# Splitting one elementwise addition between GpSimd and VectorE in a Fourier stage

## The chip, the cores and the metric

The kernel runs on one core of one Trainium2 chip. The metric is the time of one execution on the device in microseconds: the median of several executions. The kernel before takes 2247.1 us (three runs, 2241.24 to 2248.04).

## The reference

Two layers work on x of 8 batches, 32 channels, 128 x 128 pixels in fp32. Each adds to x a convolution of the group-normed x. The first layer's convolution is a spectral one. The second is a block with attention over the channels; its first operations are

```
x = x + _L1_conv_ref(_gn(x), ...)        # _gn: mean and variance over channel groups, here gn2
xn = _inorm(xa, norm1_w, norm1_b)        # per image
X = jnp.fft.rfft2(x, norm='forward')     # in each spectral convolution; only low modes are kept
```

The stage that is changed computes g = x1 * scale + shift (the group norm as one scale and one shift for each group of 4 columns), stores g, sums the squares of each image, and takes the truncated two-dimensional Fourier transform of each of the 256 images (8 batches x 32 channels).

## The kernel before, in words

The program is a row of stages. In each, every engine runs its own list of instructions in order, and the lists are tied by semaphores written by hand. A stage ends with a barrier of all engines.

The stage of the change ("s4" in the tile names) handles one channel, that is 8 images, at a time: a tile of 128 rows x 1024 columns. There are 32 such steps, two per pass of the loops (u is 0 or 1), and two buffers each for the input `xin`, the normed images `g` and the row transforms `rf`.

- SyncE loads `xin[u]` (L920) once the scaling of that buffer's last step is done.
- GpSimd waits for the load, for the store of the step two before (`stored`), for its square (`squared`) and for its row transforms (`row_ps[1]`). Then it multiplies by `gn2_scale` into `g[u]` (L933) and adds `gn2_shift` in place (L938).
- TensorE does, in one turn, the row transforms of the next step (`rows`, L871: 8 products of 128 x 128, four for each half h into its own bank), then the column transforms of the present one (`forward_cols`, L884: 128 small matmuls, four at a time on strips of 32 columns). Half h of the row transforms also waits until the last step's bank h has been copied out (`row_sb[h]`).
- ScalarE issues the store of `g` (L968), copies the row transforms of half 0 out of their bank (L895 to L897), squares all of `g` (L975) and copies the column transforms of half 0 (L961, L962).
- VectorE sums the squares (L1001), copies the row transforms of half 1 (L895 to L897) and the column transforms of half 1 (L961, L962).

The helper `now(s, i, u)` gives a semaphore and the count for this step; `prev` and `prev2` give those of the step before and of two before. Names: `copy_rows` and `copy_cols` are the two copying helpers, `turn` is one pass over both u.

Of the kernel before, what the change touches and what calls it, by code (L numbers as in the profile page):

```python
# [7 lines left out]
ALU = mybir.AluOpType  # L8
# [3 lines left out]
B, T, N = 8, 32, 128  # L12
NH = 32
P = 128
# [8 lines left out]
GRP = 4  # L23
# [148 lines left out]
def begins(s):  # L172
    return START.get((s[0] if isinstance(s, list) else s).name, 0)


def at(s, u):
    return s[u] if isinstance(s, list) else s


def now(s, i, u, by=1):  # L180

    return at(s, u), (by * (i + 1) if isinstance(s, list) else by * (2 * i + u + 1)) + begins(s)
# [19 lines left out]
def build(nc, x, w_all, consts, cat, weights, wat, out):  # L202
# [11 lines left out]
    def sem(name, n=None, starts=0):  # L214
        if n is not None:
            return [sem(f"{name}{i}", None, starts) for i in range(n)]
        s = nc.alloc_semaphore(name)
        in_stage.append(s)
        if starts:
            START[s.name] = starts  # L220
            pending.append(s)
        return s
# [28 lines left out]
    with whole:  # L251
        def keep(name, cols):
            return whole.enter_context(nc.sbuf_tensor(name, [P, cols], F32))
# [447 lines left out]
        with ExitStack() as st:  # L701
            def sb(name, cols):
                return st.enter_context(nc.sbuf_tensor(name, [P, cols], F32))
            gn2_scale, gn2_shift = keep("gn2_scale", B * 32), keep("gn2_shift", B * 32)
# [9 lines left out]
            squared, summed, sqsummed = (sem("s3_" + n, None, 1) for n in ("squared", "summed", "sqsummed"))  # L714
# [184 lines left out]
        with ExitStack() as st:  # L899
            def sb(name, cols):  # L900
                return st.enter_context(nc.sbuf_tensor(name, [P, cols], F32))
            xin = [sb(f"s4_x{u}", CW) for u in range(2)]
            g = [sb(f"s4_g{u}", CW) for u in range(2)]
            sq = sb("s4_sq", CW)
            rf = [sb(f"s4_rowft{u}", CH * 2 * N)[:, :].rearrange("w (n r) -> w n r", n=CH) for u in range(2)]
            x_in, scaled, stored = sem("s4_x_in", 2), sem("s4_scaled", 2, 1), sem("s4_stored", 2, 16)
            g_ready, squared, reduced = sem("s4_g_ready"), sem("s4_squared", 2, 1), sem("s4_reduced", None, 1)
            row_ps, col_ps = ([sem(f"s4_{n}{h}_", 2, s) for h in range(2)] for n, s in (("row_ps", 1), ("col_ps", 1)))
            row_sb = sem("s4_row_sb", 2, 1)
            col_sb = sem("s4_col_sb", 2, 1)  # L910
            small_in = sem("s4_small_in")

            with nc.Block() as block:
                @block.sync
                def _(sp):
                    sp.dma_start(small[:, :], weights[:, 0:wat["q_r"][0]]).then_inc(small_in, 16)
                    with sp.Fori(0, NT) as i:
                        for u in range(2):
                            sp.wait_ge(*prev2(scaled, i, u))
                            sp.dma_start(xin[u][:, :], laid_channel(x1_d, 2 * i + u)).then_inc(x_in[u], 16)  # L920
                    sp.wait_ge(small_in, 16)

                @block.gpsimd
                def _(pool):
                    free_all(pool)
                    with pool.Fori(0, NT) as i:
                        for u in range(2):
                            gv = g[u][:, :].rearrange("y (m j) -> y m j", j=GRP)
                            pool.wait_ge(*now(x_in, i, u, 16))
                            pool.wait_ge(*prev2(stored, i, u, 16))  # L930
                            pool.wait_ge(*prev2(squared, i, u))
                            pool.wait_ge(*prev2(row_ps[1], i, u))
                            nc.gpsimd.tensor_tensor(gv, xin[u][:, :].rearrange("y (m j) -> y m j", j=GRP),  # L933
                                                    gn2_scale[:, :].unsqueeze(2).broadcast_to([P, B * 32, GRP]), ALU.mult
                                                    ).then_inc(scaled[u], 1)
                            pool.wait_ge(*now(scaled, i, u))
                            sh = gn2_shift[:, :].unsqueeze(2).broadcast_to([P, B * 32, GRP])
                            nc.gpsimd.tensor_tensor(gv, gv, sh, ALU.add).then_inc(g_ready, 1)  # L938

                @block.tensor  # L940
                def _(pe):
                    def rows(i, u):
                        pe.wait_ge(*now(g_ready, i, u))
                        for h in range(2):
                            forward_rows(pe, i, u, h, g[u], row_ps, row_sb)

                    def turn(i, last):
                        for u in range(2):
                            if not (last and u):
                                rows(i + u, 1 - u)  # L950
                            for h in range(2):
                                forward_cols(pe, i, u, h, rf[u], row_sb, col_ps, col_sb)
                    rows(0, 0)
                    with pe.Fori(0, NT - 1) as i:
                        turn(i, False)
                    turn(NT - 1, True)

                def copy_cols(eng, op, i, u, h):
                    eng.wait_ge(*now(col_ps[h], i, u))
                    v = ps[4 + h][:, 0:8 * MF].rearrange("r (n a f) -> r a n f", n=4, a=2)  # L960
                    op(images(spec_u[:, :], i, u, 4 * h, 4 * h + 4), v[:, 0])  # L961
                    op(images(spec_v[:, :], i, u, 4 * h, 4 * h + 4), v[:, 1]).then_inc(col_sb[h], 1)  # L962

                @block.scalar
                def _(act):
                    def store(i, u):
                        act.wait_ge(*now(g_ready, i, u))
                        act.dma_start(channel_of(g_d, 2 * i + u), g[u][:, :]).then_inc(stored[u], 16)  # L968

                    def rows(i, u):  # L970
                        copy_rows(act, nc.scalar.copy, nc.scalar.mul, i, u, 0, rf[u], row_ps, row_sb, col_ps)

                    def square(i, u):
                        act.wait_ge(*prev(reduced, i, u))
                        nc.scalar.activation(sq[:, :], g[u][:, :], ACT.Square).then_inc(squared[u], 1)  # L975

                    def turn(i, last):
                        for u in range(2):
                            if not (last and u):
                                store(i + u, 1 - u)  # L980
                                rows(i + u, 1 - u)
                                square(i + u, 1 - u)
                            copy_cols(act, nc.scalar.copy, i, u, 0)
                    store(0, 0)
                    rows(0, 0)
                    square(0, 0)
                    with act.Fori(0, NT - 1) as i:
                        turn(i, False)
                    turn(NT - 1, True)
                    for u in range(2):  # L990
                        act.wait_ge(stored[u], done(stored, NT, 16))

                @block.vector
                def _(dve):
                    def rows(i, u):
                        copy_rows(dve, nc.vector.tensor_copy, nc.vector.tensor_scalar_mul, i, u, 1, rf[u], row_ps, row_sb, col_ps)

                    def turn(i, last):
                        for u in range(2):
                            dve.wait_ge(*now(squared, i, u))  # L1000
                            nc.vector.tensor_reduce(per_image(img_sumsq[:, :], i, u), sq[:, :].rearrange("y (n w) -> y n w", n=CH), AX.X,  # L1001
                                                    ALU.add).then_inc(reduced, 1)
                            if not (last and u):
                                rows(i + u, 1 - u)
                            copy_cols(dve, nc.vector.tensor_copy, i, u, 1)
                    rows(0, 0)
                    with dve.Fori(0, NT - 1) as i:
                        turn(i, False)
                    turn(NT - 1, True)
# [671 lines left out]
        with ExitStack() as st:  # L1681
# [3 lines left out]
            y = [scratch[:, (2 + u) * CW:(3 + u) * CW] for u in range(2)]  # L1685
# [10 lines left out]
            squared, reduced = sem("s9_squared"), sem("s9_reduced", None, 1)  # L1696
# [140 lines left out]
        with ExitStack() as st:  # L1837
# [24 lines left out]
            squared, reduced, zeroed = lsem("squared"), lsem("reduced", None, 1), lsem("zeroed")  # L1862
# [413 lines left out]
```

## Time and profile before

| | us |
|---|---|
| median of three runs | 2247.1 |
| the profiled execution | 2256.62 |
| its span, first to last instruction | 2254.7 |
| GpSimd busy, whole span | 568.7 (25%) |
| TensorE matmul busy, whole span | 1656.0 (73%) |
| VectorE busy, whole span | 1368.2 (61%) |

The stage stands between about 712 us (first load of x) and 856 us. In the rows, PE is the matmul side of TensorE and PEld its weight loads, DVE is VectorE, ACT ScalarE, POOL GpSimd, SP SyncE; ACTq and SPq are the sequencers that issue DMAs. A timeline row merges instructions of one line that follow each other: start, length, engine, line, operation, output and inputs, count, and in brackets the idle time before it with what ended it. Lengths of neighbouring instructions on one engine overlap a little, so a cadence is read from start to start.

### The profile page before, as it was taken

To read this page: it belongs to the slowest core of one execution; us is meant where nothing else is said; L and a number is where in the kernel's file an instruction comes from. 1 tells how busy PE (TensorE), PEld (TensorE's weight loads), DVE (VectorE), ACT (ScalarE), POOL (GpSimd) and SP (SyncE) were. 2 spreads that over 40 slices of the span, in tenths; PEclk is the share of its full clock that TensorE was granted. 3 is DMA by queue.
4 is the path that set the end of the run, shared out by engine and by line. 5 is a ranking of instruction groups with operands and counts; after the bars stand their busy time and mean duration, and the time that the engine had idled before them with its cause. 6 is when DMAs were issued, how large, how long until landed. Compare 5 with 4: busy or idle time off the path is not lost. (4 is left out here: it accounts for less than half of the span.)

```text
span 2254.7 us, 103957 instructions
## 1 busy us (share of the span) xinstructions
PE 1656.0 (73%) x42998; PEld 1396.9 (62%) x42998; DVE 1368.2 (61%) x2735; ACT 1066.0 (47%) x2333; POOL 568.7 (25%) x626
## 2 busy tenths in 40 slices
PE   6794444445884992571599999998898499994776
PEld 1794444444884991561366666677686499994665
DVE  3463545444885775796544444454454688885888
ACT  4342445543442662793244444433444355552655
POOL 0364000000002990000243443302010255551110
PEclk9897776887997996796699999999999699997999
DMA  8696999996994882000000000020838233333998
GB/s 321 195 278 164 332 325 321 327 325 227 363 363 164 259 245 105 2 0 26 15 0 0 0 0 0 1 68 28 228 104 238 85 130 130 130 121 122 383 369 327
DMA packets 176805, 384.55 MB, mean 171 GB/s; under 512 B 14176, under 2 KB 100448, under 8 KB 176352
## 3 DMA queue, kind: packets, MB, share of 16 engines
q1 hardware_dynamic: 111200, 274.42, 37.4%
q10 hardware_dynamic: 60928, 92.42, 12.2%
q0 software_dynamic: 4608, 16.78, 1.9%
q8 instruction: 44, 0.72, 0.1%
q14 instruction: 25, 0.20, 0.0%
HBM read 261.54 MB, written 122.03 MB: 170 GB/s over the span
## 5 line engine op out<-in xcount | busy, mean ns | idle before, releaser
L1433 DVE COPY s_hx<-bank 128x512 f32<-128x512 f32 x264 | 170.0, 685 | 197.8 <-PE bank L1381 197.8
L622 PE MATMUL bank<-s_mov,s_w 128*32 128x32 f32 x8320 | 142.7, 241 | 193.1 <-DMA s_w<-in_w 158.2
L622 PEld LDWEIGHTS bank<-s_mov,s_w 128*32 128x32 f32 x8320 | 130.8, 137 | 205.0 <-DMA s_w<-in_w 196.4
L1433 ACT COPY s_hx<-bank 128x512 f32<-128x512 f32 x264 | 141.8, 589 | 222.5 <-PE bank L1381 222.5
L1661 PE MATMUL bank<-cst,s_chunk 128*64 128x128 f32 x1536 | 202.9, 290 | 50.0 <-POOL s_chunk L1889 22.3
L1381 PE MATMUL bank<-s_diag,s_col 32*32 32x256 f32 x8448 | 200.5, 390 | 43.4 <-POOL s_diag L1354 34.0
L1661 PEld LDWEIGHTS bank<-cst,s_chunk 128*64 128x64 f32 x1536 | 188.7, 189 | 59.7 <-POOL s_chunk L1889 23.0
L1662 PE MATMUL bank<-cst,s_chunk 128*64 128x128 f32 x1536 | 203.1, 290 | 0.0
L1662 PEld LDWEIGHTS bank<-cst,s_chunk 128*64 128x64 f32 x1536 | 188.7, 189 | 0.0
L1381 PEld LDWEIGHTS bank<-s_diag,s_col 32*32 32x32 f32 x8448 | 111.8, 103 | 100.3 <-issue 75.1
L1671 PE MATMUL bank<-cst,s_half 128*128 128x128 f32 x1024 | 132.8, 285 | 39.9 <-ACT s_half L1679 39.9
L1671 PEld LDWEIGHTS bank<-cst,s_half 128*128 128x128 f32 x1024 | 123.5, 197 | 47.8 <-ACT s_half L1679 47.1
L1396 PE MATMUL bank<-s_hx,scratch 128*32 128x128 f32 x4224 | 143.5, 277 | 0.5 <-ACT s_flat L1441 0.5
L884 PE MATMUL bank<-cst,s_rowft 128*32 128x66 f32 x8192 | 132.4, 221 | 4.9 <-DVE s_rowft L897 2.8
L1354 POOL TENSOR_TENSOR s_diag<-s_coef,cst 128x1024 f32<-128x1024 f32 x66 | 131.8, 1997 | 0.0
L1353 POOL COPY s_col<-spec_u 128x128 f32 (+1 forms) x66 | 19.1, 290 | 442.2 <-DVEq L1484 232.7
L1396 PEld LDWEIGHTS bank<-s_hx,scratch 128*32 128x32 f32 x4224 | 107.9, 110 | 36.3 <-issue 28.3
L884 PEld LDWEIGHTS bank<-cst,s_rowft 128*32 128x32 f32 x8192 | 121.7, 109 | 13.0 <-DVE s_rowft L897 3.0
L634 ACT COPY s_mov<-s_raw 64x416 f32<-64x416 f32 x80 | 44.8, 560 | 166.9 <-DMA s_raw<-xs_d 166.8
L634 DVE COPY s_mov<-s_raw 64x416 f32<-64x416 f32 x80 | 30.0, 375 | 152.8 <-DMA s_raw<-xs_d 150.8
L1679 ACT COPY s_half<-bank 128x512 f32<-128x512 f32 x128 | 72.0, 588 | 97.1 <-DVE s_res L2256 46.5
L933 POOL TENSOR_TENSOR s_g<-s_x,gn_scale 128x1024 f32<-128x1024 f32 x32 | 64.5, 2015 | 181.6 <-DMA s_x<-x_d 180.9
(356 smaller groups left out, 3964.0 us busy)
## 6 DMA issues: line engine op xcount, KB each, us to landing
s_w<-in_w SPq DMA_DIRECT2D x80, 832.0 KB, 17.8
s_x<-in_x SPq DMA_DIRECT2D x96, 512.0 KB, 6.1
s_x<-x_d SPq DMA_DIRECT2D x64, 512.0 KB, 5.2
s_y<-y_d SPq DMA_DIRECT2D x64, 512.0 KB, 4.0
s_raw<-xs_d SPq DMA_DIRECT2D x32, 520.0 KB, 14.7
ds_d<-s_d POOLq DMA_DIRECT2D x32, 512.0 KB, 10.6
s_d<-ds_d SPq DMA_DIRECT2D x32, 512.0 KB, 6.4
x_d<-s_x ACTq DMA_DIRECT2D x32, 512.0 KB, 6.8
```

The costliest lines, as they stand in the source:

```text
L622: last = nc.tensor.matmul(ps[g][32 * q:32 * q + 32, 32 * jj:32 * jj + 32], wv[:, j, q, :], mcol[:, q, j, :], start=True, stop=True, tile_p ...
L634: copy(mv[p0:p0 + 64, :, f, 0, :, js], rv[u][p0:p0 + 64, :, :, js])
L884: last = nc.tensor.matmul(o[rows, :], rf[:, 4 * h + k, part * N + 32 * q:part * N + 32 * q + 32], K(name), start=(part == 0), stop=(part = ...
L933: nc.gpsimd.tensor_tensor(gv, xin[u][:, :].rearrange("y (m j) -> y m j", j=GRP), gn2_scale[:, :].unsqueeze(2).broadcast_to([P, B * 32, GRP ...
L1354: nc.gpsimd.tensor_tensor(diag[g][:, :].rearrange("p (m k) -> p m k", k=KQ), coef[:, bass.ds(f * 2 * NH, 2 * NH)].unsqueeze(2).broadcast_t ...
L1381: last = nc.tensor.matmul(ps[bank][32 * q:32 * q + 32, 256 * h:256 * h + 256], col[g][rows, c0:c0 + 32], diag[g][rows, 256 * q:256 * q + 256],
L1396: last = nc.tensor.matmul(ps[6][32 * b:32 * b + 32, g * P:(g + 1) * P], probs_t[:, m * 32:(m + 1) * 32], hx[:, m * P:(m + 1) * P], start=( ...
L1433: op(hx5[:, b0:b0 + 2, :, r, :], ps[bank][:, :].rearrange("p (b n c) -> p b n c", b=2, n=8)).then_inc(bank_sb[bank], 1)
L1661: nc.tensor.matmul(bank[0:64, k * N:(k + 1) * N], s, K("inv_re"), start=True, stop=True)
L1662: last = nc.tensor.matmul(bank[64:128, k * N:(k + 1) * N], s, K("inv_im"), start=True, stop=True)
L1671: last = nc.tensor.matmul(bank[:, k * N:(k + 1) * N], half[:, k * N:(k + 1) * N], K("inv_w"), start=True, stop=True)
L1679: nc.scalar.copy(half[:, :], bank[:, :]).then_inc(half_sb[h][u], 1)
```

## The change

GpSimd still scales all 8 images. It adds the shift to the first four only (columns 0 to 511 of the tile, `B * 16` groups of 4), and VectorE adds it to the last four as soon as the scaling is done. The one semaphore `g_ready` becomes two pairs, `g_pool` and `g_dve`. TensorE's half 0 (images 0 to 3) waits for `g_pool`, half 1 for `g_dve`. ScalarE waits for both before it issues the store. VectorE's addition stands at the head of each half turn, before the sum of the squares.

```diff
                             pool.wait_ge(*now(scaled, i, u))
-                            sh = gn2_shift[:, :].unsqueeze(2).broadcast_to([P, B * 32, GRP])
-                            nc.gpsimd.tensor_tensor(gv, gv, sh, ALU.add).then_inc(g_ready, 1)
+                            lo = gv[:, 0:B * 16]
+                            nc.gpsimd.tensor_tensor(lo, lo, gn2_shift[:, 0:B * 16].unsqueeze(2).broadcast_to([P, B * 16, GRP]), ALU.add
+                                                    ).then_inc(g_pool[u], 1)
...
                     def rows(i, u):
-                        pe.wait_ge(*now(g_ready, i, u))
-                        for h in range(2):
+                        for h, half_ready in enumerate((g_pool, g_dve)):
+                            pe.wait_ge(*now(half_ready, i, u))
                             forward_rows(pe, i, u, h, g[u], row_ps, row_sb)
...
                     def store(i, u):
-                        act.wait_ge(*now(g_ready, i, u))
+                        act.wait_ge(*now(g_pool, i, u))
+                        act.wait_ge(*now(g_dve, i, u))
...
+                    def shift(i, u):
+                        hi = g[u][:, :].rearrange("y (m j) -> y m j", j=GRP)[:, B * 16:]
+                        dve.wait_ge(*now(scaled, i, u))
+                        nc.vector.tensor_tensor(hi, hi, gn2_shift[:, B * 16:].unsqueeze(2).broadcast_to([P, B * 16, GRP]), ALU.add
+                                                ).then_inc(g_dve[u], 1)
+
                     def turn(i, last):
                         for u in range(2):
+                            if not (last and u):
+                                shift(i + u, 1 - u)
                             dve.wait_ge(*now(squared, i, u))
...
+                    shift(0, 0)
                     rows(0, 0)
```

## Rows read from the trace of the kernel before

**Rows 1.** The page's busy times: us, share of the span, instructions.
```profile
PE 1656.0 (73%) x42998; PEld 1396.9 (62%) x42998; DVE 1368.2 (61%) x2735; ACT 1066.0 (47%) x2333; POOL 568.7 (25%) x626
```
**Rows 2.** Busy time in a stretch: length, engines, PEclk, DMA share, GB/s.
```profile
722.00:780.00 58.00, 56.66 (x1899) 52.93 (x1899) 42.50 (x82) 37.60 (x84) 56.55 (x29) 0.98 0.83 255
```
**Rows 3.** Waits from 716 to 852 us: total us, times, longest.
```profile
PEld bank L871 <- POOL s_g L938: 27.6, 19, 22.0
DVE spec_u L961 <- PE bank L884: 22.0, 30, 0.8
```
**Rows 4.** Timeline of the stage, 772 to 779 us.
```profile
772.09 2.03 POOL L938 TENSOR_TENSOR s_g<-s_g,gn_shift 128x1024 f32<-128x1024 f32 x1
...
774.24 1.86 PEld L871 LDWEIGHTS bank<-cst,s_g 128*128 128x128 f32 x16 [0.28 <-POOL s_g L938]
...
774.29 0.38 ACTq L968 DMA_DIRECT2D g_d<-s_g  x1
...
776.22 1.90 PEld L884 LDWEIGHTS bank<-cst,s_rowft 128*32 128x32 f32 x128
...
778.26 1.86 PEld L871 LDWEIGHTS bank<-cst,s_g 128*128 128x128 f32 x16
...
778.46 0.40 DVE L961 COPY spec_u<-bank 128x132 f32 x1 [0.69 <-PE bank L884]
778.70 0.39 DVE L962 COPY spec_v<-bank 128x132 f32 x1
778.94 1.18 DVE L1001 TENSOR_REDUCE img_sumsq<-s_sq 128x1024 f32 x1
```
**Rows 5.** The store's line: issue ns min/median/max, first and last start; landing.
```profile
L968 ACTq DMA_DIRECT2D g_d<-s_g x32: 377/378/403, 720.7 to 848.1; - x32
...
DMA to landing us min/median/max: 3.2/3.5/4.4
```
**Rows 6.** VectorE's L328: ns min/median/max, start us of first and last.
```profile
L328 DVE TENSOR_TENSOR s_q<-s_x x32: 691/692/693, 4.6 to 54.7; 128x512 f32<-128x512 f32 x32
```
**Rows 7.** Timeline at 725 us: VectorE's last copy and the load behind it.
```profile
725.51 0.41 DVE L897 COPY s_rowft<-bank 128x256 f32<-128x256 f32 x1
...
725.98 0.97 PEld L871 LDWEIGHTS bank<-cst,s_g 128*128 128x128 f32 x8 [0.22 <-DVE s_rowft L897]
```
**Rows 8.** One store with its landing, GpSimd after it; landings of the first two loads.
```profile
790.62 0.38 ACTq L968 DMA_DIRECT2D g_d<-s_g  x1
...
DMA to landing us min/median/max: 4.2/4.2/4.2
...
794.91 2.02 POOL L933 TENSOR_TENSOR s_g<-s_x,gn_scale 128x1024 f32<-128x1024 f32 x1 [0.38 <-DMA g_d<-s_g]
...
712.60 0.88 SPq L920 DMA_DIRECT2D s_x<-x_d  x2
...
DMA to landing us min/median/max: 3.8/4.1/4.5
```
**Rows 9.** Timelines of other stages: GpSimd and VectorE side by side.
```profile
1794.76 1.91 POOL L1895 TENSOR_TENSOR s_y<-s_y,y_scale 128x1024 f32<-128x1024 f32 x1
1795.76 0.94 DVE L2063 COPY cross<-s_prod 128x8 f32 x1
...
2082.03 0.77 POOL L2131 TENSOR_TENSOR s_chunk<-spec_o,conv_scale 128x264 f32 x1 [2.88 <-PE bank L1662]
2082.21 0.73 DVE L2251 SCALAR_TENSOR_TENSOR s_res<-s_m,s_m_scale,s_res 128x128 f32<-128x128 f32 x1
...
2164.27 1.23 DVE L2256 TENSOR_TENSOR s_res<-s_res,s_x 128x1024 f32<-128x1024 f32 x1
2165.01 0.99 POOL L2131 TENSOR_TENSOR s_chunk<-spec_o,conv_scale 128x264 f32 x1 [4.52 <-PE bank L1662]
```
**Rows 10.** Timeline of TensorE in the last stage: batches after idling.
```profile
2102.22 2.05 PE L1671 MATMUL bank<-cst,s_half 128*128 128x128 f32 x16 [2.04 <-ACT s_half L1679]
...
2123.47 3.11 PE L1671 MATMUL bank<-cst,s_half 128*128 128x128 f32 x16 [2.25 <-ACT s_half L1679]
```

More of the change, by code:

```diff
@@ L906, in build @@
             x_in, scaled, stored = sem("s4_x_in", 2), sem("s4_scaled", 2, 1), sem("s4_stored", 2, 16)
-            g_ready, squared, reduced = sem("s4_g_ready"), sem("s4_squared", 2, 1), sem("s4_reduced", None, 1)
+            g_pool, g_dve, squared, reduced = sem("s4_g_pool", 2), sem("s4_g_dve", 2), sem("s4_squared", 2, 1), sem("s4_reduced", None, 1)
             row_ps, col_ps = ([sem(f"s4_{n}{h}_", 2, s) for h in range(2)] for n, s in (("row_ps", 1), ("col_ps", 1)))
```

## The prediction, made before the changed kernel was timed

> **What bounds the kernel now.** I read the page's busy shares first: no engine is full over the whole span [rows 1], so the change has to be read from its own stage, the forward transform of the normed images at about 712 to 856 us. The stretch view of 722 to 780 us shows that stage in its steady state: TensorE busy 56.66 of 58 us and GpSimd 56.55, both at 97 to 98%, VectorE 42.50 (73%), and the clock at its upper level [rows 2]. So two engines are at the bound together. The view of waits says which is ahead: TensorE's loads waited 27.6 us for GpSimd's shift, 22.0 of them once, at the stage's start, so some 5.6 us are spread over the rest; VectorE waited 22.0 us for the column transforms (L884), which will matter more [rows 3].
>
> The timeline gives one turn. GpSimd: scale 2.02 [rows 8], shift 2.03 [rows 4], back to back. TensorE: from the start of a row transform (L871) at 774.24 to the column transforms (L884) at 776.22 is 1.98, from there to the next row transform at 778.26 is 2.04; its floor is 4.02 us a turn. The 32 stores are issued from 720.7 to 848.1, so a turn takes 127.4/31 = 4.11 us [rows 4, 5]. GpSimd's bound is only 0.09 us above TensorE's.
>
> **The change, part by part.** GpSimd's shift falls from 1024 to 512 columns. Its unseen price lies between 0 and 2.03; I take half plus a little, 1.08, and its turn is then 2.02 + 1.08 + 0.1 = 3.2 us. With TensorE alone left the most that could be won is 0.09 x 31 = 2.8 us, and up to 1 us at the start, where the first images are ready that much earlier (I take 0.7). VectorE gets 32 additions of 128x512 with both inputs in SBUF; the same shape takes 0.692 us at L328 [rows 6], and 42.50/58 of its time was used, so by busy time it fits: 0.73 x 4.11 + 0.69 = 3.7 of 4.11 us.
>
> It doesn't fit in its place. VectorE runs in order, and shift(i + u, 1 - u) is at the head of a turn, behind copy_cols of the turn before, which waits for the end of that turn's column transforms. In TensorE's order the row transform that needs the shift comes straight behind those column transforms. Times from a start c of L884 at 776.22: VectorE's L961 starts 2.24 later (778.46), L962 0.24 later, the next instruction 0.24 later (778.94) [rows 4]. So the shift can start at c + 2.72 and ends at c + 3.41. TensorE gets word 0.06 us after VectorE's end (725.51 + 0.41 to 725.98) [rows 7], and the second half of the row transform, 0.99, still stands before the next L884. Together 3.41 + 0.06 + 0.99 = 4.46 us a turn, though nothing collides. The added wait holds TensorE, with all column transforms queued behind it; GpSimd's earlier half (start without the wait) is already inside this sum. Price: (4.46 - 4.11) x 31 = +11. The reduction and the row copies come later on VectorE and keep their slack, as 3.7 is below 4.46. ScalarE now waits for the later half before it issues the store, and its row copies and square move by the same 0.7 or more; the square then ends about 2.6 after the shift, which is ahead of the store's landing below, so they cost nothing of their own.
>
> Next, what GpSimd does at the moment of the shift. Its scale of a tile waits for the store of the tile two before it. I count from S, the end of VectorE's shift: the store is issued about 0.10 later (GpSimd's end to ScalarE's issue was 0.17, to TensorE 0.12, and VectorE's word is 0.06 faster), it lands in 3.2 to 4.4, median 3.5, and GpSimd starts 0.09 after a landing (790.62 + 4.2 to 794.91) [rows 5, 8]. So the scale starts at S + 0.19 + 3.4 = S + 3.6. VectorE's next shift is due at S + 0.06 + 0.99 + 2.72 = S + 3.77. GpSimd comes first, by 0.1 to 0.4, whenever the store lands in under 3.58.
>
> What then happens, the trace shows elsewhere. A VectorE copy of 8 columns started at 1795.76 beside a GpSimd addition from 1794.76 to 1796.67 and ended at 1796.70. A VectorE instruction with two SBUF inputs, 128 columns, started at 2082.21 beside GpSimd's 2082.03 to 2082.80 and ended at 2082.94. The other way, GpSimd's L2131 of 128x264 took 0.99 from 2165.01, when VectorE's L2256 was under way from 2164.27 to 2165.50, against 0.77 for the same L2131 at 2082.03 [rows 9]. Whoever is first holds the other off to its end. The late one ends 0.14 after for 128 columns; at 1.04 ns a column ((1224 - 692)/512) 512 columns end 0.54 after. GpSimd's scale ends 2.02 after its start. So in a turn with the collision shift to shift is 0.19 + 3.4 + 2.02 + 0.54 = 6.15 us instead of 4.46.
>
> The Trainium skill, SBUF — State Buffer, section "SBUF: two separate sides", says this as a rule: VectorE and GpSimd arbitrate for a shared pair of ports, an exclusive lock held for the whole instruction, which binds VectorE when it has two SBUF inputs. Taken with a whole 0.69 behind GpSimd's end it would give 6.30 a turn rather than the rows' 6.15. GPSIMD Engine Reference, section "Engine selection", says elementwise work belongs on VectorE; by it alone the change would win, and the rows bear out only its durations.
>
> Does it collide in each turn? After a collision the next load of x (issued at once when the scale ends) precedes the store by only 0.5 us. Two loads so spaced landed in 3.8 and 4.5 us [rows 8]; both transfers of a turn fill the DMA engines to 83% of 4.08 us, 3.4 us together [rows 2], so they can't both be quick. With a landing of about 4.3 the scale starts at S + 4.5, behind the shift: no collision, 4.46. In that turn the load comes 2 us after the store, as now, landing 3.2 to 3.5, and the next turn collides. So the turns alternate: (4.46 + 6.15)/2 = 5.31 us, +1.20 x 31 = +37, less 0.7 at the start: **+36 us**. The bounds per turn are 0 collisions (+10) and all (2.04 x 31 - 1 = +62).
>
> Clock: in a collision TensorE idles from the end of its first half, S + 0.06 + 0.99 + 2.04 + 0.99 = S + 4.08, to S + 6.15 + 0.06: 2.1 us. After 2.04 us of idling 16 matmuls took 2.05 (2.4 GHz); after 2.25 they took 3.11, part of it at 1.2 GHz [rows 10]. I take no loss, and keep +1.6 us for each collision as the far end: 16 x 1.6 = +25.
>
> **Sum.** The profiled execution takes 2256.6 us (span 2254.7 and 1.9 around it), 9.5 above the median of 2247.1; I add the difference to both: 2292 for a like profile, 2283 for the median.
>
> **Rivals.** (1) Late shift without collisions: landings over 3.58, or no holding off against long GpSimd additions. +10, 2257. For it: the margin is 0.1 to 0.4 us, several landings now are 3.6 to 3.7. Against: the min is 3.2 and two rows show the holding off. 0.22. (2) Collision in nearly each turn, or alternation with the clock falling: +62 or 36 + 25 = +61, 2308. For it: idling is right between the two rows; against: loads and stores crowd. 0.20. (3) On the other side: TensorE's floor becomes the turn, with the shift hidden; -2.8 - 0.7, 2243.6, less than can be told from none. It needs the shift to end 0.06 before TensorE's first half does (c + 2.04 + 0.99), that is by c + 2.97, and it ends at c + 3.41. It would decide if copy_cols started 0.44 us earlier. 0.06. (4) The addition isn't moved at all: excluded, the code issues it on VectorE. My forecast: 0.52.
>
> **Numbers.** What can be told from no change is about 0.3%, 6.7 us. Case 1 is +10, which with terms 0.1 us smaller is +7, so a few hundredths of it count as no change, together with case 3: slower 0.92, same 0.06, faster 0.02. The range runs from case 1 with smaller terms, 2255, to just above case 2, 2314.
>
> **What would show it.** A turn of 4.46 and one of about 6.1 in turn in the times of the store issues; the wait of TensorE's L871 now put down to VectorE's new addition, 0.4 us in one turn and 2 in the other; additions on VectorE of 0.69 and of up to 2.2 us, ending 0.54 after GpSimd's scale; GpSimd's shift at 1.08 with idling before its scale, released by the store's landing. Equal turns of 4.46 with additions all of 0.69 make case 1 right; turns of 4.02 to 4.1 make the argument of order wrong; a granted clock under 1 in the stage gives the share of the clock.

## The result, and where the profile after shows the time

The changed kernel takes 2280.5 us (median of four runs, 2273.8 to 2295.8) against 2244.2 for before in the same comparison: a ratio of 1.0207, 95% interval 1.0163 to 1.0252. It is slower, by 36 us between the medians and by some 46 (37 to 57) by the ratio; whether by more than 2% is not settled.

The whole time is a coarse measure here. The first instruction of the stage ahead of this one (the clearing of `s_sum`) stands at 544.9 us in the profile of before and at 522.9 in that of after, though nothing in front of it differs; so earlier stages moved by 22 us from one execution to the next, and the profiled execution of after (2273.8) is only 17 us above that of before. I therefore read each kernel by the stage itself: from the start of its first to the start of its last shift, 31 turns. Before: 718.7 to 846.0, 127.3 us. After: 696.8 to 870.0, 173.2 us, 45.9 more. This yardstick compares GpSimd's shift, which runs ahead of TensorE, with VectorE's addition, and flatters before by some 3 us: from the start of the first scale to the end of the last column transforms it is 139.8 us (716.62 to 856.45) and 182.7 us (694.74 to 877.45), 42.9 more.

The line of VectorE's new addition in the profile after (length in ns min/median/max, first and last start), and who waited for it (total us, times):

```profile
L1003 DVE TENSOR_TENSOR s_g<-s_g,gn_shift x32: 670/1406/2415, 696.8 to 870.0; 128x512 f32<-128x512 f32 x32
...
  ACT s_rowft L895: 84.5, 30
  PEld bank L871: 31.1, 30
  PE bank L871: 24.5, 24
```

It takes 0.67 to 0.69 alone, as L328 did [rows 6], and up to 2.4. TensorE (PEld and PE) now waits for VectorE, 30 times in the 31 turns, where it waited for GpSimd before [rows 3]. Parts of two turns of the timeline after:

```profile
730.50 2.00 POOL L933 TENSOR_TENSOR s_g<-s_x,gn_scale 128x1024 f32<-128x1024 f32 x1
730.60 1.15 PE L871 MATMUL bank<-cst,s_g 128*128 128x128 f32 x8 [0.54 <-POOL s_g L938]
730.69 2.36 DVE L1003 TENSOR_TENSOR s_g<-s_g,gn_shift 128x512 f32<-128x512 f32 x1
732.58 1.43 POOL L938 TENSOR_TENSOR s_g<-s_g,gn_shift 128x512 f32<-128x512 f32 x1
...
733.11 1.16 PE L871 MATMUL bank<-cst,s_g 128*128 128x128 f32 x8 [1.35 <-DVE s_g L1003]
733.28 0.38 ACTq L970 DMA_DIRECT2D g_d<-s_g  x1
...
734.19 2.06 PE L884 MATMUL bank<-cst,s_rowft 128*32 128x66 f32 x128
...
736.93 0.69 DVE L1003 TENSOR_TENSOR s_g<-s_g,gn_shift 128x512 f32<-128x512 f32 x1
...
737.86 0.38 ACTq L970 DMA_DIRECT2D g_d<-s_g  x1
737.90 2.02 POOL L933 TENSOR_TENSOR s_g<-s_x,gn_scale 128x1024 f32<-128x1024 f32 x1 [3.90 <-DMA g_d<-s_g]
```

These rows show one addition of each kind. At 730.50 GpSimd's scale starts 0.19 us ahead of VectorE's addition, which then lasts until 733.05, 0.55 after the scale's end at 732.50. At 736.93 GpSimd is late: its scale waited 3.90 us for the store issued at 733.28 and starts at 737.90, when the addition (to 737.62) is over. Without the turns of the start-up and the clock, the additions start 4.5 and 6.2 us apart in turn. GpSimd is held off too: its shift starts at 732.58 beside the held-off addition and takes 1.43 (median 1.42) where it takes 1.10 alone. The two stores issued at 733.28 and 737.86 landed after:

```profile
DMA to landing us min/median/max: 4.6/4.6/4.6
...
DMA to landing us min/median/max: 3.3/3.3/3.3
```

Two turns took 7.9 and 7.7 us. In the first of them TensorE idled twice, and then its clock fell. The last two rows are stretches of one us: length, busy time of PE, PEld, DVE, ACT and POOL, then the granted clock.

```profile
752.24 1.15 PE L871 MATMUL bank<-cst,s_g 128*128 128x128 f32 x8 [0.66 <-POOL s_g L938]
754.67 1.87 PE L871 MATMUL bank<-cst,s_g 128*128 128x128 f32 x8 [1.28 <-DVE s_g L1003]
756.47 2.93 PE L884 MATMUL bank<-cst,s_rowft 128*32 128x66 f32 x128
...
755.00:756.00 1.00, 1.00 (x7) 1.00 (x6) 0.74 (x1) 0.62 (x2) 0.56 (x1) 0.50 0.78 164
...
760.00:761.00 1.00, 0.69 (x7) 0.49 (x5) 1.00 (x2) 0.00 (x0) 1.00 (x1) 1.00 0.00 0
```

Eight matmuls took 1.87 us instead of 1.16 and the column transforms 2.93 instead of 2.06, at a granted clock of 0.50 (1.2 GHz); at 760 it is back at 2.4 GHz.

### The profile page after: what moved, and what is told of

Same layout as the page of the kernel before. It is cut to its first block and busy times, and to the rows that moved or that the text cites. A ratio compares the mean times of both kernels' runs of the same rounds, so it can differ in the third digit from the quotient of the medians.

```text
span 2271.8 us, 104071 instructions
## 1 busy us (share of the span) xinstructions
PE 1666.2 (73%) x42998; PEld 1400.7 (62%) x42998; DVE 1414.0 (62%) x2767; ACT 1064.6 (47%) x2333; POOL 545.1 (24%) x626
## 5 line engine op out<-in xcount | busy, mean ns | idle before, releaser
L1672 PEld LDWEIGHTS bank<-cst,s_chunk 128*64 128x64 f32 x1536 | 188.1, 188 | 59.7 <-POOL s_chunk L1900 23.0
L1682 PEld LDWEIGHTS bank<-cst,s_half 128*128 128x128 f32 x1024 | 120.9, 194 | 46.8 <-ACT s_half L1690 46.2
L1365 POOL TENSOR_TENSOR s_diag<-s_coef,cst 128x1024 f32<-128x1024 f32 x66 | 131.8, 1998 | 0.0
L871 PE MATMUL bank<-cst,s_g 128*128 128x128 f32 x512 | 77.2, 298 | 55.0 <-POOL s_g L938 28.8
```

What stands on the lines that cost most here:

```text
L871: last = nc.tensor.matmul(ps[2 * h][:, k * N:(k + 1) * N], tile[:, (4 * h + k) * N:(4 * h + k + 1) * N], K("f1"), start=True, stop=True)
L1365: nc.gpsimd.tensor_tensor(diag[g][:, :].rearrange("p (m k) -> p m k", k=KQ), coef[:, bass.ds(f * 2 * NH, 2 * NH)].unsqueeze(2).broadcast_t ...
L1672: nc.tensor.matmul(bank[0:64, k * N:(k + 1) * N], s, K("inv_re"), start=True, stop=True)
L1682: last = nc.tensor.matmul(bank[:, k * N:(k + 1) * N], half[:, k * N:(k + 1) * N], K("inv_w"), start=True, stop=True)
```

## The experiments

All lengths are of the stage in one profiled execution, first to last start of VectorE's addition (of GpSimd's shift where VectorE has none), 31 turns.

| kernel | steady turn, us | stage, us | above before |
|---|---|---|---|
| before | 4.08 | 127.3 | |
| changed | 4.5 and 6.2 in turn | 173.2 | 45.9 |
| the same, second profile (e8_again) | 4.5 and 6.2 in turn | 173.5 | 46.2 |
| shift from PSUM (e1_psum) | 4.54 | 142.4 | 15.1 |
| addition moved (e2_order) | 3.89 and 4.26 in turn, 4.07 | 131.8 | 4.5 |
| both (e3_both) | 4.07 | 128.3 | 1.0 |
| no store in the loop (e4_nostore) | 4.99 and 5.13 | 159.3 | 32.0 |
| loads behind stores (e5_load_after_store) | 4.5, 6.1, 7.7 | 187.0 | 59.7 |
| the same, second profile (e9_load_again) | 4.5 to 5.5 | 150.9 | 23.6 |
| scale in two pieces (e6_split_scale) | 4.55 and 5.2 to 5.5 | 157.0 | 29.7 |
| GpSimd alone, two pieces (e7_two_pieces) | 4.22 | 130.8 | 3.5 |

From the first scale to the end of the last column transforms e1 is 14.1 us above before, e2 2.7 above and e3 1.2 below.

**Without the holding off: e1_psum.**

```diff
+                    nc.vector.tensor_copy(ps[6][:, 0:B * 16], gn2_shift[:, B * 16:]).then_inc(sh_ps, 1)
+                    dve.wait_ge(sh_ps, 1)
...
-  nc.vector.tensor_tensor(hi, hi, gn2_shift[:, B * 16:].unsqueeze(2)...
+  nc.vector.tensor_tensor(hi, hi, ps[6][:, 0:B * 16].unsqueeze(2)...
```

> VectorE's addition of the changed kernel keeps its place, but takes the shift from PSUM (copied there once), so it has one input in SBUF. Theory (order plus holding off): additions of 0.7 us all through, no turn of 6.2 us, every turn 4.46 us, so 31 x 0.35 = 11 us above before, near 2255. Rival 1 (VectorE simply has too much work, or the wait on two engines costs): the turns stay at 4.5 and 6.2 in alternation, 2280. Rival 2 (only the holding off costs, the place in the order is harmless): turns of 4.1 us, same as before.

Measured: 2264.7 us against 2243.8, ratio 1.0085 (1.0052 to 1.0117), so +19 (12 to 26). The line of the addition, and a collision in time that is none in length:

```profile
L1006 DVE TENSOR_TENSOR s_g<-s_g,bank x32: 668/678/690, 713.3 to 855.7; 128x512 f32<-128x512 f32 x32
...
764.82 2.01 POOL L933 TENSOR_TENSOR s_g<-s_x,gn_scale 128x1024 f32<-128x1024 f32 x1 [1.14 <-DMA g_d<-s_g]
764.95 0.69 DVE L1006 TENSOR_TENSOR s_g<-s_g,bank 128x512 f32<-128x512 f32 x1
```

GpSimd's scale is ahead again, by 0.13 us, and the addition takes 0.69. All 30 gaps after the first are 4.52 to 4.57. So the second SBUF input is what made this addition wait for GpSimd, and this part of the loss, the two turns with the lower clock included, is 173.2 - 142.4 = 30.8 us. Of the other 15.1, 14.1 go with the place in the order (e1 against e3 below); both rivals of this run fall.

**Without the place in the order: e2_order, and both: e3_both.**

```diff
                         for u in range(2):
-                            if not (last and u):
-                                shift(i + u, 1 - u)
                             dve.wait_ge(*now(squared, i, u))
...
                             if not (last and u):
                                 rows(i + u, 1 - u)
+                            if not last:
+                                shift(i + 1, u)
                             copy_cols(dve, nc.vector.tensor_copy, i, u, 1)
...
                     rows(0, 0)
+                    shift(0, 1)
```

> Only the place is changed: VectorE adds the shift for the step two ahead between its row copies and its column copies, so that it no longer stands behind the column copies on TensorE's path; both inputs stay in SBUF. Theory: the addition starts 3.5 us after a row transform and GpSimd's next scale 3.75 us after it, so VectorE is first in most turns: 4.1 us with some turns of about 5.1 where GpSimd is first, 4.3 on average, 2250. Rival 1 (VectorE has too much work): over 5 us a turn, 2280. Rival 2 (holding off is all and happens wherever the addition stands): alternation goes on with 4.1 and 5.1 or 6.2, mean over 4.6, 2260 or more.

> Both edits: the shift from PSUM and the new place. Theory: nothing is left but TensorE's floor, 4.02 to 4.08 us a turn, 1 to 3 us less than before in the stage, which can't be told from before in the whole time. Rival (VectorE has too much work, 3.7 us of 4.0): 4.3 us a turn or more, 6 us above before.

Measured: e2 2244.8, ratio 1.0016 (0.998 to 1.0052); e3 2247.6, ratio 1.0002 (0.9969 to 1.0035): neither can be told from before. In e2 the addition with both inputs in SBUF:

```profile
764.51 0.68 DVE L1003 TENSOR_TENSOR s_g<-s_g,gn_shift 128x512 f32<-128x512 f32 x1
764.98 2.09 POOL L933 TENSOR_TENSOR s_g<-s_x,gn_scale 128x1024 f32<-128x1024 f32 x1 [0.88 <-DMA g_d<-s_g]
765.04 2.05 PE L871 MATMUL bank<-cst,s_g 128*128 128x128 f32 x16
...
740.00:840.00 100.00, 98.39 (x3518) 92.34 (x3507) 90.98 (x173) 66.53 (x147) 78.91 (x49) 1.00 0.85 257
```

VectorE is first, by 0.47 us, and it is GpSimd's scale that grows (2.09). TensorE is busy 98.39 of 100 us and VectorE 90.98, so too much work on VectorE is excluded as the cause. My 4.3 for e2 was too high in the steady part: VectorE comes first in nearly each turn, and the mean of 4.25 comes from the first four turns, 22.0 us against 16.6 in before. I had expected e3's stage 1 to 3 us shorter than before's; it is 1.0 longer by the starts and 1.2 shorter by the end of the column transforms, so a gain of some 1 us is all that there can be. With TensorE busy 98% of the time, 4.07 a turn is its floor in practice, and before's steady turn is 4.08 already (its mean of 4.11 has two turns of 4.4 and 4.5 in it). In the whole time the best version of the idea can't be told from the kernel before.

**What makes the turns alternate: e4_nostore, e5_load_after_store, e9_load_again.** In e4 the store is replaced by its semaphore's increment, and 32 stores of one buffer follow behind the loop. In e5 each load of x also waits until the store of the step three before it has landed:

```diff
                             sp.wait_ge(*prev2(scaled, i, u))
+                            sp.wait_ge(stored[1 - u], 16 * (i + u - 1) + begins(stored))
                             sp.dma_start(xin[u][:, :], laid_channel(x1_d, 2 * i + u)).then_inc(x_in[u], 16)
```

> The changed kernel with the stores of g taken out of the loop (32 stores of one buffer follow after it, so the stored g is not the right one, and these add some 45 us behind the loop). GpSimd's scale then waits for the square and not for a landing. Theory: the scale starts 2.3 us after the end of VectorE's addition, always ahead of the next addition at 3.77, ends at 4.35, and the addition ends 0.54 later: every turn about 4.9 us, none of 4.5 or 6.2. Rival (the alternation is not from the store's landing): 4.5 and 6.2 in turn stay.

> The changed kernel, but each load of x also waits until the store of the step three before it has landed, so that a store always has the DMA engines to itself. Theory: the store then lands in 3.2 to 3.4 us each time, GpSimd's scale is always ahead of VectorE's addition, and every turn collides: 6.2 us or more a turn, additions of 2.3 us each, stage at least 20 us longer than the changed kernel's 173, whole time 20 to 25 us above it; TensorE idles about 2.1 us in every turn, so its clock may fall more often and add to it. Rival (the alternation does not come from load and store crowding each other): 4.5 and 6.2 stay in turn.

> The kernel with the loads behind the stores' landings, profiled once more, since its timed executions spread from 2253 to 2317 us while its profiled one had a stage of 187 us. Theory (GpSimd's scale and VectorE's addition fall due within 0.2 us of each other, so the pattern is settled anew in each execution): another sequence of turns of 4.5, 6.2 and 7.7 us and a stage shorter or longer by several us. If the same sequence comes back, the spread of the times is from elsewhere.

Measured for e4 (one execution of 2335.5 us, with the stores behind the loop in it): additions of 1.26 and 1.14, each of the 30 between the first and the last held off (median 1.20, first the addition's line, then what GpSimd's scale waited for):

```profile
L1004 DVE TENSOR_TENSOR s_g<-s_g,gn_shift x32: 676/1199/1794, 707.0 to 866.4; 128x512 f32<-128x512 f32 x32
...
POOL s_g L933 <- ACT s_sq L977: 46.0, 30, 1.6
```

The scale is released by the square, and every turn collides, at 5.06 in the mean (4.9 expected). Nothing of 4.5 or 6.2 is left, so the alternation needs the store's landing.

e5 and e9 are the same program in two executions. The lines of VectorE's addition and the landings of the 32 stores, first in e5:

```profile
L1007 DVE TENSOR_TENSOR s_g<-s_g,gn_shift x32: 670/2210/2439, 709.7 to 896.7; 128x512 f32<-128x512 f32 x32
...
DMA to landing us min/median/max: 3.2/3.3/6.0
```

and in e9:

```profile
L1007 DVE TENSOR_TENSOR s_g<-s_g,gn_shift x32: 668/692/1793, 689.6 to 840.5; 128x512 f32<-128x512 f32 x32
...
DMA to landing us min/median/max: 3.2/4.5/6.0
```

The first five turns are the same within 0.1 us. Then the store issued at 733.09 in e5 landed after 3.9 us, and the one at the same place in e9, issued at 712.98, after 4.6. What followed, first in e5:

```profile
737.04 2.01 POOL L937 TENSOR_TENSOR s_g<-s_x,gn_scale 128x1024 f32<-128x1024 f32 x1 [1.00 <-DMA g_d<-s_g]
737.16 2.44 DVE L1007 TENSOR_TENSOR s_g<-s_g,gn_shift 128x512 f32<-128x512 f32 x1
```

and in e9:

```profile
717.05 0.69 DVE L1007 TENSOR_TENSOR s_g<-s_g,gn_shift 128x512 f32<-128x512 f32 x1
717.62 2.02 POOL L937 TENSOR_TENSOR s_g<-s_x,gn_scale 128x1024 f32<-128x1024 f32 x1 [1.30 <-DMA g_d<-s_g]
```

From there on the stores of e5, but for the last, landed in 3.2 to 3.3 us, and 19 of its 27 additions were held off for a length over 2 us; of the other eight, seven end the seven turns of 7.5 to 7.9 us, in which the clock fell as above and VectorE came when the scale was nearly over. In e9 the stores took mostly 3.5 to 5.6 us, only four of these additions took more than 0.8 us (0.86 to 1.25), and the stage is 36 us shorter. That is the link from landing to collision that I had claimed. But the edit doesn't force an early landing, as I had expected. The reason is argued from the two traces, not tested: with turns of 6.1 us a load and a store follow each other and each lands early, which keeps the turns colliding; with turns of 4.5 they overlap and land late, which keeps most of them apart. The timed executions of e5 spread from 2253 to 2317 us, the profiled one with 2303 among the three longest. The other eight have a ratio to before of 1.0084 (1.0050 to 1.0118), +11 to +27 us, so they lie below the changed kernel and not 20 us above it: that number of my expectation was wrong, and so was the stage of at least 193, in both executions. Which pattern each timed execution had was not seen.

**How long the holding off lasts: e6_split_scale.** GpSimd's scale is issued as two instructions of 512 columns, with a semaphore each.

> The changed kernel with GpSimd's scale cut into two instructions of 512 columns (1.1 us each). Theory (an instruction is held off to the end of the one that runs, and no longer): VectorE comes in after the first piece, its additions are 1.5 us at most, no turn of 6.2; a colliding turn is 0.19 + 3.4 + 1.1 + 0.54 = 5.2 us, and as the load now comes behind the store nearly each turn collides: 5.2 us throughout, stage about 163. Rival (GpSimd keeps VectorE out over both pieces): 6.2 us stay, additions of 2.3.

```profile
767.27 2.60 POOL L937 TENSOR_TENSOR s_g<-s_x,gn_scale 128x512 f32<-128x512 f32 x2 [0.60 <-DMA g_d<-s_g]
767.46 1.46 DVE L1007 TENSOR_TENSOR s_g<-s_g,gn_shift 128x512 f32<-128x512 f32 x1
...
L937 POOL TENSOR_TENSOR s_g<-s_x,gn_scale x2: 1099/1322/1546, 767.3 to 768.3; 128x512 f32<-128x512 f32 x2
```

The last row is the same pair, piece by piece: 1.10 us from 767.27, then 1.55 from 768.3. The addition ends at 768.92, 0.55 after the first piece and within the second, which is the longer one; the longest addition is 1.60 where the changed kernel had 2.42. So VectorE was held off to the end of one instruction and got in ahead of the next. The colliding turns are 5.2 to 5.5, at and above the 5.2 expected; that nearly each turn would collide was wrong: 11 of 31 turns were of 4.5 to 4.6, and the stage is 157 us where I had 163.

**TensorE's early half alone: e7_two_pieces.** The kernel before, with the shift as two instructions on GpSimd and a semaphore for each half.

> One part of the change alone: the kernel before, with GpSimd's shift in two pieces of 512 columns and TensorE's half 0 waiting for the first only; VectorE adds nothing. Theory: GpSimd's turn is 2.10 + 1.06 + 1.06 = 4.22 us by the cadence of its pieces in the changed kernel, TensorE's early start gains nothing as GpSimd sets the turn: 4.2 us a turn, 4 us above before in the stage. Rival (TensorE's early half is what costs): turns of 4.5.

Turns of 4.22 us throughout and 3.5 us more in the stage, as expected: one instruction more costs GpSimd 0.14 us, and turns of 4.5 don't come from TensorE's two waits. A cost to TensorE of up to 0.15 us would not be seen here, as GpSimd sets the turn. (Its one timed execution took 2257.2 us; one run can't place a difference of a few us.)

**The clock: e8_again.**

> The changed kernel once more, for a second profile. Theory: the same alternation of 4.5 and 6.2; the turns of 7.7 to 7.9, in which TensorE's clock fell, stand at other places or are more or fewer, since its idle time of about 2.1 us lies at the edge. If the stage has the same length to 1 us with such turns at the same places, the fall is tied to the program.

The alternation came back with a stage of 173.5 us, and within these 31 turns again two with the lower clock (7.79 and 7.80), the first as before in the 11th gap, the second in the 22nd instead of the 24th. TensorE had idled 0.53 + 1.34 us ahead of the first fall and 0.67 + 1.28 ahead of the second. Its whole execution took 2302.5, 29 more than the first profiled one with the same stage, which again lies outside this stage. The idle time doesn't tell them apart: 0.54 + 1.35 us in the turn shown from 730.60 on left the clock up. Why two of some fifteen colliding turns lose the clock and the others don't is open.

## Why the prediction was right, and what was off in it

- **Direction and size.** Forecast 2283 (+36), measured 2280.5. The stage grew by 45.9 and not by 36, so the nearness of the total owes something to luck, the scatter of the other stages; the ratio's interval (+37 to +57) leaves my +36 just outside.
- **The floor.** I put TensorE's turn at 4.02 us from one turn and GpSimd's at 4.11 from a mean, and so the most to be won at 2.8 us. With GpSimd out of the way the turn is 4.07 (e2, e3) against a steady 4.08 in before: about 1 us in the stage. This term was too large, and the forecast doesn't hang on it.
- **The place in the order.** Forecast 4.46 us for a turn without a collision, measured 4.54 (e1). The step that missed is the half row transform behind the shift: I took half of the 1.98 of 16 matmuls in one go, 0.99, but with a wait ahead of it the half takes 1.08 to the next line (733.11 to 734.19). The rest held: VectorE's word to TensorE 0.06 (733.05 to 733.11), and 2.74 from the column transforms' start to the next addition (734.19 to 736.93), forecast 2.72.
- **The holding off.** Forecast that the addition ends 0.54 after GpSimd's scale, measured 0.55. The Trainium skill's rule of an exclusive lock for the whole instruction (SBUF — State Buffer, "SBUF: two separate sides") agrees with e1, e4 and e6. Behind the GpSimd instruction only 0.55 of VectorE's 0.69 us were still to pay. I left out that GpSimd's shift would be held off in turn: forecast 1.08, measured 1.42 in the median. In the turn shown this cost nothing: it ended at 734.01, and TensorE came to its half at about 736.4.
- **The alternation.** Forecast 4.46 and 6.15, landings of 3.2 to 3.5 and about 4.3; measured 4.54 and 6.2, landings of 3.3 and 4.5 to 4.8. A pair is 10.75 us and not 10.61: +2 us in 31 turns. One reading was too simple: I let the store's landing alone set the start of the colliding scale, but the GpSimd shift ahead of it (729.37, 1.10 long) ended at 730.47 and the store issued at 727.10 landed 3.3 us later, at 730.4, just before the scale at 730.50. Both bounds fall together there, so a somewhat earlier landing would not have brought that scale forward.
- **The clock.** I charged nothing and kept 25 us at the far end. Two turns lost it, and with the second collision that follows each of them they cost (7.88 + 5.82 - 10.75) + (7.72 + 5.96 - 10.75) = 5.9 us. A step that I left out stands in it: TensorE's first half now also waits for GpSimd's piece in a colliding turn, which adds nothing to the turn, as the second half waits anyway, but is idle time (0.54 and 0.66 in the two turns shown).
- **The start.** I gave a credit of 0.7. The first four turns took 23.3 us, against 21.5 for two pairs: a loss of 1.8, so 2.5 us more than forecast; by the end of the column transforms the whole stage lost 3 us less, so part of this term is the yardstick. Together 36 + 2 + 6 + 2.5 is about the 46 measured.
- **Rivals.** Rival 1 (no collisions) is what e1 makes real, at +15 in the stage and not +10. Rival 3 needed the addition 0.44 us earlier; e2 moved it by more, and what loss is left (4.5 us in the stage) stands in its first four turns.

## What to carry to other kernels

An instruction moved to an engine with idle time has to be placed, not only fitted: ask what stands ahead of it in that engine's order and whether that waits for the very engine that needs the result. Here a VectorE addition with two SBUF inputs also waited out the GpSimd instruction that was running; taking one input from PSUM avoided that, and so did issuing it ahead of GpSimd's, which then waited instead. One SBUF input is no safe rule by itself: the copy of 8 columns was held off at 1795.76, too [rows 9]. Where two engines meet at nearly the same moment in each turn, compare turns in the trace and not only medians, since one program can run in more than one pattern, as e5 and e9 did.

## What the runs showed of the hardware that was not expected

- The same program ran in two patterns in two executions, with stages of 187.0 and 150.9 us; they parted in the sixth turn, where one store landed after 3.9 and 4.6 us (medians of all stores 3.3 and 4.5). That each pattern keeps itself up is argued.
- A group of eight matmuls of 128x128 that starts after a wait takes 1.08 us to the next line, where half of the 1.98 of 16 in one go is 0.99.
- TensorE's clock fell after 0.66 + 1.28 us of idling around 1.15 us of work, and not after 0.54 + 1.35 in the turn shown; in a second execution (e8_again) it fell after 0.53 + 1.34.
- Of two GpSimd instructions issued back to back the second let VectorE's waiting addition in ahead (e6_split_scale: the addition took 1.46 us and the second piece 1.55 instead of 1.10).
